# Per-graph finish on VectorE for unit 1 of a graph-attention layer, with a new order in the last quarter

**Trace summary.** One profiled execution on the slowest core, in us unless ns is written; L12 is line 12 of the kernel. 1 busy time (PEld: TensorE's weight loads), 2 busy tenths in 40 slices (PEclk: granted clock), 3 DMA queues, 4 the chain that ended last, 5 costly groups with the idle time before them and its releaser, 6 DMA issues.

```text
span 108.3 us, 2222 instructions; the slowest of 8 cores (107.0 to 108.3 us)
## 1 busy us (share of the span) xinstructions
PE 101.2 (93%) x718; PEld 91.4 (84%) x718; DVE 93.8 (87%) x269; ACT 73.6 (68%) x202; POOL 52.2 (48%) x56
## 2 busy tenths in 40 slices
PE   5999999999999999999999999999999999999900
PEld 2357688889997999999999999999999999999600
DVE  5789999979999999999987967999869788887970
ACT  2414679999899999896854983672547858787100
POOL 5223805098778900499994360004072260286950
PEclk9999999999999999999999999999999999999995
DMA  2999996700000000000000000000000000001154
GB/s 60 142 240 330 334 213 148 129 0 3 0 0 0 6 0 0 0 0 0 6 0 0 3 0 6 0 0 0 0 3 6 0 0 0 0 0 61 45 190 103
DMA packets 5536, 5.49 MB, mean 51 GB/s; under 512 B 900, under 2 KB 4868, under 8 KB 5524
## 3 DMA queue, kind: packets, MB, share of 16 engines
q1 hardware_dynamic: 5504, 5.31, 19.3%
q10 hardware_dynamic: 20, 0.03, 0.1%
HBM read 4.29 MB, written 1.05 MB: 49 GB/s over the span
## 4 chain that ended last, share of the span: by engine, by line
PE 82%; DMA 6%; DVE 3%; SPq 2%; ACT 2%; issue 1%; DVEq 0%
PE bank L497 10%; PE bank L489 9%; PE bank L490 9%; PE bank L491 9%; PE bank L613 7%; PE bank L614 7%; PE bank L615 7%; DMA z<-in_L_gnn_W_heads_dram 6%; PE bank L645 3%; PE bank L583 3%; PE bank L564 3%; PE bank L684 3%; PE bank L692 2%; PE bank L539 2%; ACT wheads_h L812 2%; PE bank L524 1%
## 5 line engine op out<-in xcount | busy, mean ns | idle before, releaser
L1199 POOL TENSOR_TENSOR h_l<-elu_out,h_h 128x512 fp32r<-128x512 f32 x10 | 12.9, 1296 | 16.6 <-ACT h_h L827 13.9
L613 PE MATMUL bank<-wout_h,h_h 128*128 128x256 f32 x64 | 18.3, 286 | 0.0
L614 PE MATMUL bank<-wout_l,h_h 128*128 128x256 f32 x64 | 18.0, 281 | 0.0
L615 PE MATMUL bank<-wout_h,h_l 128*128 128x256 f32 x64 | 17.9, 280 | 0.0
L489 PE MATMUL bank<-g_h,wheads_h 128*128 128x256 f32 x48 | 13.9, 289 | 0.0
L491 PE MATMUL bank<-g_h,wheads_l 128*128 128x256 f32 x48 | 13.4, 279 | 0.0
L490 PE MATMUL bank<-g_l,wheads_h 128*128 128x256 f32 x48 | 13.4, 279 | 0.0
L1164 POOL TENSOR_TENSOR rstd<-ve,half_power 128x2 f32<-128x2 f32 (+1 forms) x10 | 6.9, 691 | 12.4 <-DVE ve L867 12.3
L739 ACT ACTIVATE z<-z,z_shift 128x128 f32<-128x128 f32 x32 | 12.5, 406 | 0.0
L999 DVE SCALAR_TENSOR_TENSOR elu_out<-elu_exp,bank 128x512 f32<-128x512 f32 x16 | 10.8, 680 | 1.6 <-ACT elu_exp L764 1.6
L613 PEld LDWEIGHTS bank<-wout_h,h_h 128*128 128x128 f32 x64 | 12.0, 188 | 0.2
(11 more groups left out here) (151 smaller groups left out, 305.0 us busy)
## 6 DMA issues: line engine op xcount, KB each, us to landing
z<-in_L_gnn_W_heads_dram SPq DMA_DIRECT2D x4, 256.0 KB, 6.2
elu_out<-in_L_gnn_W_out_dram SPq DMA_DIRECT2D x2, 512.0 KB, 9.4
x_in<-in_x_dram SPq DMA_DIRECT2D x3, 256.0 KB, 7.2
out_dram<-z SPq DMA_DIRECT2D x3, 256.0 KB, 2.8
w_f<-in_L_gnn_w_dram SPq DMA_DIRECT2D x2, 256.0 KB, 9.3
x_in<-in_x_dram SPq DMA_DIRECT2D x2, 128.0 KB, 2.8
ao_all<-in_L_gnn_a_out_dram SPq DMA_DIRECT2D x1, 256.0 KB, 10.7
out_dram<-z SPq DMA_DIRECT2D x2, 128.0 KB, 2.9
```

The source lines that it names most:

```text
L613: pe.matmul(psum, h1_h[:, p % 2, head, o, cols], wo_h[:, k, :], start=(k == 0), stop=False)
L614: pe.matmul(psum, h1_h[:, p % 2, head, o, cols], wo_l[:, k, :], start=False, stop=False)
L615: mm = pe.matmul(psum, h1_l[:, p % 2, head, o, cols], wo_h[:, k, :], start=False, stop=(k == KH - 1))
L1199: pool.tensor_tensor(place, value, high_part.bitcast(F32), ALU.subtract).then_inc(done["pool"], 1)
```

**Timings so far.**

| what | value |
|---|---|
| time, median of 3 runs | 109.85 us (109.83 to 109.92) |
| the profiled execution | 110.17 us |
| its span on the slowest core (core 0) | 108.3 us |
| spans of the 8 cores | 107.0 to 108.3 us |
| PE busy | 101.2 us, 93% |
| DVE busy | 93.8 us, 87% |
| ACT busy | 73.6 us, 68% |
| POOL busy | 52.2 us, 48% |
| share of PE in the chain that ended last | 82% |

**Task.**

```python
h = relu(layernorm(x))                                # x: 64 x 128 x 256
h = elu(gat_heads(h, adj, W_heads, a_heads))          # 4 heads of 256, concatenated to 1024
out = elu(gat_heads(h, adj, W_out[None], a_out[None])[:, 0])   # layer 2: one head, 1024 -> 256
y = relu(out @ w1 + b1) @ w2 + b2 + out
x + (y - mean(y)) / sqrt(var(y) + 1e-5) * ln_gamma + ln_beta

def gat_heads(x, adj, W, a):                          # per head
    Wh = x @ W;  f1 = Wh @ a[:O];  f2 = Wh @ a[O:]
    e = where(adj > 0, leaky(f1[:, None] + f2[None, :], 0.01), -1e9)
    return softmax(e) @ Wh
```

**Patch.**

`ALONE` goes from 2 to 1: unit 1 takes the route `Yc`, `Ye` on DVE, and its steps `Ynb1`, `Yn1`, `Yg1` and `Yo1` are gone. The store of unit 1 is issued first, then units 0, 2, 3, 4. The last quarter of all four lists is in a new order, and some steps are on other engines: among them `rl1`, `ob2` and `Wl14` go from DVE to POOL, `oh1` and `On3` from DVE to ACT, and `Mae1`, `Mbe2`, `Mbe0`, `Nh4`, `Nh7` and `P2e3` come to DVE. `Ma4` and `Mb4` stand ahead of `Yi3` and `Y3`. No function is changed.

```diff
--- before.py
+++ after.py
@@ -28,8 +28,8 @@
 
 UNITS1 = ((0, 1), (1, 1), (2, 2), (4, 2), (6, 2))
 UNITS2 = ((0, 2), (2, 2), (4, 2), (6, 1), (7, 1))
-ALONE = 2
-STORES = (0, 2, 1, 3, 4)
+ALONE = 1
+STORES = (1, 0, 2, 3, 4)
 SPLIT_UNITS = 2
 BY_PE = 2
 FIRST_HEADS = (2, 3, 0, 1)
@@ -41,15 +41,15 @@
     S3@6 hT4@3 Q7 F3@7 PT0@1 F4@2 S4@5 PT1@6 S5@3 W0@7 W1@1 PT2@6 W2@4 PT3@0 S6@5 W3@2 S7@6 G4@7 G5@0 G6@3 G7@1 Na0@7
     Na1@5 W4@0 PT4@6 PT5@3 W5@1 W6@4 W7@2 G8@6 G9@3 Nb0 Nb1 G10@0 PT6@1 Na2@6 PT7@4 G11@3 Na3@1 G12@4 G13@0 R0@5 W8@3
     W9@4 G14@5 W10@2 Nb2 G15@0 W11@3 Nb3 P2_0@4 W12@7 O0@5 W13@2 R1@0 Na4@4 W14@3 Na5@6 Nb4 P2_1@7 W15@0 Mb0@5 O1@1
-    Yi0@2 Ma0@7 Nb5 Na6@1 Na7@3 R2@7 Nb6 Nb7 Mb1@0 P2_2@4 R3@7 Ma1@6 R4@5 Y0 O2@0 Yi1@7 P2_3@4 Y1 O3@6 P2_4@5 Ma2@1
-    Mb2@3 O4@4 Yi2@0 Y2 Mb3@2 Ma3@5 Mb4@1 Yi3@3 Y3 Ma4@6 Yi4@4 Y4
+    Yi0@2 Ma0@7 Nb5 Na6@3 Na7@0 R2@5 Nb6 Nb7 R3@7 Mb1@4 Ma1@1 P2_2@5 R4@7 Y0 O2@1 P2_3@4 Yi1@6 Y1 O3@5 Mb2@7 P2_4@4
+    Ma2@0 Yi2@3 O4@1 Y2 Mb3@2 Mb4@6 Ma3@4 Ma4@7 Yi3@0 Y3 Yi4@5 Y4
 """.split()
 ACT_ORDER = """
     aH0 hTe0 whH0 whH1 whH2 whH3 hTe1 Qe0 Qe2 LNr2 Fh0 woH1 Fh1 hTe2 Su0 LNr3 Fh2 Se0 Su1 Su2 Su3 Se1 Fh3 Se2 Fh4 Se3
     Hh2 Su4 PTe2 Wn1 We0 PTe3 We1 Se4 Su5 Wh1 Gh5 Su6 Hh3 Gh7 Su7 Se5 Wn2 Wn3 We2 We3 PTe4 Wh2 PTe5 Se6 We4 Wn5 Wh3
     We5 Wh4 Wn6 We6 Se7 Gh9 Gh10 Wn7 PTe7 fh0 We7 Wh6 Gh11 Gh13 Ru0 Wn9 We8 We9 Re0 Wh8 Nh0 Wn10 Wh9 We10 Gh15 Wn11
-    We11 Wn12 Wh10 We12 Oe0 Nh2 Ru1 Re1 We13 Wn14 Wn15 We14 We15 Wh13 Oe1 Wh14 Mae0 Wh15 Nh4 Ru2 Nh5 fh1 Re2 Mbe0 rh0
-    Ru3 Re3 Mae1 Ru4 rh1 Re4 Nh6 On2 Nh7 Oe2 P2e3 Yn0 Oe3 P2e4 Mae2 Mbe2 On4 Oe4 Yn1 Mbe3 Mae3 Mbe4 Mae4
+    We11 Wn12 Wh10 We12 Oe0 Nh2 Ru1 Re1 We13 Wn14 Wn15 We14 We15 Wh13 Wh14 Oe1 fh1 Wh15 Mae0 oh1 rh0 Ru2 Re2 Ru3 Re3
+    Mbe1 Nh5 rh1 Ru4 Re4 On2 Oe2 Nh6 On3 Yn0 Oe3 P2e4 Mae2 On4 Oe4 Mbe3 Mbe4 Mae3 Mae4
 """.split()
 DVE_ORDER = """
     LNs0 LNr0 aL0 LNs1 wa0 LNr1 wa1 wa2 wa3 wa4 wa5 LNs2 wa6 wa7 LNb2 waS0 MK0 LNs3 Fl0 LNs4 LNb3 woH0 Fl1 Sm0 LNb4
@@ -57,12 +57,12 @@
     Wv1 Gh4 Sr4 Gl4 Gl5 Gh6 Sm5 Gl6 Gl7 woL2 Sr5 Sp5 Sm6 Wv2 Hl3 Wv3 Hh4 Wn4 PTl4 PTl5 Wl2 Sr6 Sm7 Wv4 Wv5 Gh8 Wh5 Gl8
     Wv6 Sr7 Nd0 Gl9 PTe6 PTl6 Nd1 PTl7 Gl10 Nh1 Gl11 Gh12 Gl12 Wv7 Gl13 Rm0 Wh7 Wn8 Wv8 Gh14 Rr0 Wv9 Gl14 Wv10 Rp0
     Gl15 xb1 P2e0 Nd2 Nd3 Wv11 xb3 On0 Wl10 Wv12 Wh11 Rm1 Wl11 Wn13 Ov0 Wh12 Rr1 Nh3 Rp1 Wv13 oh0 ol0 Nd4 P2e1 Wl12
-    On1 Ov1 Wv14 Nd5 oh1 Wv15 Wl14 ol1 Wl15 Rm2 Nd6 Rr2 Rp2 Nd7 Mbe1 P2e2 Rm3 Rr3 ob1 Rm4 rl1 Rp3 Yst0 Rr4 Rp4 Ov2
-    Ynb0 On3 ob2 Yst1 Ov3 Ynb1 Ov4 Yst2 ob4 Yc2 Yst3 Ye2 Yc3 Yst4 Yc4 Ye3 Ye4
+    Wv14 On1 Wv15 Mbe0 Wl15 Nd5 Nh4 Ov1 xb4 ol1 Rm2 Nd6 Rr2 Nd7 Rp2 Rm3 Mae1 ob1 Rr3 P2e2 Rp3 Rm4 Yst0 P2e3 Rr4 Nh7
+    Rp4 Ov2 Ynb0 Yst1 Yc1 Mbe2 Ov3 Ye1 Ov4 ob4 Yst2 Yc2 Ye2 Yst3 Yc3 Yst4 Ye3 Yc4 Ye4
 """.split()
 POOL_ORDER = """
     LNp0 LNp1 whL0 whL1 LNp2 LNp3 LNp4 Sp0 woL0 Sp1 whL2 Sp2 Sp3 Hl2 whL3 Wl0 Wl1 Sp4 woL3 Wl3 Wl4 Sp6 Wl5 Sp7 Hl4 xb0
-    xb2 fl0 Wl6 Wl7 Wl8 Wl9 ob0 Wl13 xb4 fl1 rl0 Yp0 Yg0 Yp1 ob3 Yo0 Yp2 Yg1 Yp3 Yo1 Yp4
+    xb2 fl0 Wl6 Wl7 Wl8 Wl9 ob0 Wl13 Wl14 fl1 rl0 rl1 Yp0 ob2 Yp1 Yg0 ob3 Yo0 Yp2 Yp3 Yp4
 """.split()
 ORDERS = {"pe": PE_ORDER, "act": ACT_ORDER, "dve": DVE_ORDER, "pool": POOL_ORDER}
```

**Effect.** New time over old: 0.9968, so close to no change.

The kernel after takes 109.50 us (median of 12 runs) and the kernel before 109.88 us beside it. The ratio is 0.9968, with a 95% interval of 0.9953 to 0.9983: 0.35 us less, between 0.2 and 0.5 us. A ratio leaves out the slow runs of both kernels, so it can stand a little off the ratio of two medians. The profiled execution of the kernel after took 109.49 us, and the spans of its cores run from 106.9 to 107.7 us.

A forecast was written before the change was run, and what follows sets the result against it. The prediction took TensorE as the bound in the last quarter, with VectorE leading only in the four us behind. Gains of 0.2 us (TensorE's wait) and 0.05 us (store) made 0.25 us less: 109.6 us, range 109.1 to 110.2 us.

The forecast's parts named there:

- TensorE is the bound up to the end of Y4, and shuffles among the other engines don't show: Last quarter: TensorE busy 4.00 of 4.00 us from 97 to 101 us, so most moves between other engines can't show.
- Ma4, unit 4's first feed-forward matmuls, ahead of Y3, unit 3's last ones, gives back 0.2 us: Unit 4's last matmuls: their 0.24 us wait for ScalarE's relu lies behind other matmuls, so about 0.2 us goes.
- The 2.05 us from the end of Y4 to VectorE's last end stay, as the extra work fits: Kernel's end: VectorE's last steps keep their 2.05 us; unit 1's extra 1.7 us fits, as rl1 and ob2 leave.
- The store's move is worth 0.1 us at most: Final stores: unit 1's store moves several us forward, leaving the last store less traffic, worth 0.1 us at most.
- The way to the other side: Ahead of Y1: TensorE waits for rl1 on GpSimd, losing 0.6 us, giving 110.2 us; slower by over 0.2%: chance 0.25.

**Why the time came out as forecast though three of its terms were wrong.**

The prediction was 109.6 us, by 0.25 us less than before, and 109.50 us were measured, a ratio of 0.9968 (0.9953 to 0.9983). Direction and size hold, but they are a sum of larger terms, two of which cancel.

The main cause of the gain is the store of unit 1, 256 KB, which has left the bunch at the end. Before, it was issued at 103.97 us, 1.1 us ahead of the last store, and from VectorE's last end to the end of the span 3.16 us passed on the median core; after, 2.17 us. With that store left out, the old kernel took 109.13 us, 0.8 us less than in full (0.5 to 1.1 us), and the piece was 2.55 us. With only the stores' order changed, so that unit 1's store went out between the last two, 0.6 us ahead of the last, the new kernel took 110.53 us, 1.0 us more, and the piece was 3.33 us. The remaining 0.4 us come from VectorE's finishing unit 3 ahead of unit 4's centring, so that the last two stores stand 1.0 us apart and not 0.4 us: with the old order of these instructions in the new kernel the piece was 2.57 us. That last size is rough, as the piece differed by 0.15 us between two runs with the same stores.

Step by step:

- **TensorE is the bound up to the end of Y4, and shuffles among the other engines don't show.** Right up to Y2, unit 2's last matmuls: from the first matmul of unit 2's scores to Y2 12.77 us passed before and 12.72 us after.
- **Ma4, unit 4's first feed-forward matmuls, ahead of Y3, unit 3's last ones, gives back 0.2 us.** The mechanism is right and the size was off (Mb4 stood ahead of Y3 before already): from the start of Y2 to the end of Y4 6.42 us became 5.90 us, 0.52 us less. The row of the matmuls said 0.24 us of idle time, but matmul rows overlap, and the end of the one before is modelled; the row of the weight loads ahead of the same matmuls said 0.48 us. The starts tell it: from the last turning matmuls (L670) to Y4 (L692) 101.89 - 101.27 = 0.62 us before, 101.60 - 101.38 = 0.22 us after, and the four matmuls themselves took 1.13 us and then 1.03 us. With Ma4 put back in the new kernel this piece was 6.85 us (a second wait, ahead of Y3, came with it), yet the time rose by 0.1 us only, within its interval, since VectorE was not ready for Y4 anyway; by the pieces the move is worth 0.3 us.
- **The 2.05 us from the end of Y4 to VectorE's last end stay, as the extra work fits.** Wrong: they became 2.94 us. VectorE's instructions had come to lie beside GpSimd's: the addition of b2 for unit 4 took 1.04 us and not 0.41 us beside GpSimd's residual for unit 0, and the two instructions that finish unit 1 took 1.62 us and not 0.88 us beside GpSimd's scaling for unit 0 and its addition of b2 for unit 3. VectorE took up unit 4 0.70 us after TensorE was done. With GpSimd's residual cut to two columns per graph, and VectorE's work unchanged, the addition of b2 took 0.43 us, VectorE took up unit 4 0.10 us after TensorE was done, the piece was 2.33 us and the whole kernel 108.88 us, 0.6 us faster than the new kernel. Another 0.22 us is GpSimd's last root, 0.78 us and not 0.56 us with a VectorE instruction beside it; the order that parts the two gave 0.23 us back.
- **The store's move is worth 0.1 us at most.** Wrong by a factor of five or more: 0.98 us by the median core and 0.77 us by the mean of the cores, together with the wider gap between the last two stores; 0.6 us of it is the store itself. The trace of the kernel before had three stores issued within 1.6 us and the DMA engines busy at a share of 1.0 from 105.0 to 106.5 us; the estimate rested on no row, and did not ask what the last store waited behind.
- **The way to the other side, TensorE waiting for unit 1's low part on GpSimd.** It did not happen: that instruction ran from 90.45 us for 1.39 us and was done at 91.84 us, and Y1 started at 92.06 us, right behind the turning matmuls. GpSimd took 0.7 us longer over it than VectorE had, but it was done 0.2 us before TensorE came to it.

By median cores the terms are -0.05 (up to Y2), -0.52 (TensorE), +0.89 (VectorE) and -0.98 us (store), in sum -0.66 us; by means of the cores -0.44 us, as two of the eight cores had a short last piece before already (2.3 us). The time fell by 0.38 us. The pieces come from one profiled execution each, and that of the kernel before, at 110.17 us, was a slower one than its median of 109.88 us; between the two profiled executions the time fell by 0.68 us. So the terms show which way each part went and roughly how far, and not how the 0.38 us divide.

The change is also one whole. The new order of the end without the move of unit 1 made the old kernel 1.3 us slower (111.55 us where it took 110.19 us on the same chip, ratio 1.0122). VectorE's finishing instructions then lay beside unit 1's scaling and residual on GpSimd and took 1.46 us longer in sum (1.76 for 0.88 us and 1.06 for 0.48 us), and the piece from the end of Y4 to VectorE's last end grew by 1.92 us; no run parted the two.

The Trainium skill, page "SBUF — State Buffer", section "Who interferes with whom", says that a VectorE instruction with two SBUF inputs contends with a GpSimd instruction that reads SBUF, that the pair of ports they share is an exclusive lock, and that a VectorE instruction with at most one SBUF input does not contend, its 2-port modes set aside. The traces agree on who is held up: b2's addition and the finishing instruction read two SBUF tiles and were held up. An instruction of VectorE with one input in PSUM (L1026) took its usual 0.41 us in the kernel after, though it started 0.24 us into GpSimd's residual, and so did the centring with 0.48 us beside that residual in the kernel before.

**What to carry to other kernels.**

A large store that is ready early should be gone before the last small ones, and those should stand apart: here 256 KB cost 0.6 us of the last piece and 0.8 us of the time when issued 1.1 us ahead of the last store, more than the 0.3 us that TensorE's better order was worth. Before moving elementwise work onto VectorE, look in the timeline whether its instructions with two SBUF inputs will overlap with GpSimd's; one such collision cost 0.6 us here. When a forecast sum lands, compare its terms piece by piece between common events on each core: this one was near only because a term of -1.0 us had been put at next to nothing and one of +0.9 us at nothing.

**What the runs showed of the hardware.**

- **A held-up VectorE instruction of 128x256 elements ended 0.28 us after GpSimd's, whatever its own start.** In the kernel after GpSimd's instructions end at 97.75 us (96.96 + 0.79) and 99.16 us (97.72 + 1.44), and VectorE's beside them at 98.03 us (96.41 + 1.62) and 99.44 us (98.40 + 1.04). In the old kernel with the new end order it is 104.84 us and 105.12 us. The remainder went with the width: one of 128x512 elements (L1114 in the kernel after, from 81.44 us for 1.06 us) ended 0.55 us after GpSimd's, and one of 128x2 (L1044 in the kernel before, from 97.06 us for 0.56 us) 0.02 us after it. GpSimd loses too: its residual took 1.44 us, having started while VectorE's was running, against 1.27 us in the kernel before, and its addition of b2 for unit 3 took 0.79 us against 0.61 us.
- **Even a root of 128x1 elements on GpSimd is stretched**, from 0.56 to 0.78 us, by a 128x256 VectorE instruction with two SBUF inputs beside it; this was seen for unit 3's root before, for unit 4's after, and in the kernel with the short residual, and was gone where the centring stood beside it.
- **The last store's confirmation also comes later under traffic.** Before, the last packets ran between 106.5 and 107.0 us and the span ended at 108.3 us; after, they ran in the same half microsecond and the span ended at 107.7 us. So about 0.6 us of the slowest cores' difference of 1.1 us (3.23 against 2.14 us) lies behind the last packet. The same holds with the last two stores 0.4 us apart in the new kernel: of the 0.4 us more in the last piece some 0.3 us lie behind the last packet. The Trainium skill, page "DMA: Bandwidth & Descriptors", section "Latency and other measured facts", puts most of a transfer's fixed cost on the receipt from HBM, which grows with HBM's load; these rows are in line with that, but no run here separates one core's traffic from the others'.
- **Open:** why two of the eight cores of the kernel before had the short last piece, 2.3 us, with the same instructions. Their last packets ended 1.5 us after VectorE, those of the other six 1.9 to 2.1 us after it, and what the traffic of the other cores has to do with it no run here separates. It is not peculiar to the profiled execution: in another one of this kernel two neighbouring cores had spans of 107.0 and 106.8 us and the other six 107.7 to 108.3 us.
